# Two loops of a graph network on one core: y's bias seeded into the banks, and the attention turn reordered

### What does this kernel compute?

```python
h = relu(layernorm(x))
# attention: e over the edges and the self-loops
hw = (h @ W).reshape(n, 4, 64)
e = leaky_relu(al_src[src] + al_dst[dst], 0.2)        # al = einsum(hw, a)
alpha = exp(e - segment_max(e)[dst]) / (segment_sum(...)[dst] + 1e-16)
y = segment_sum(hw[src] * alpha, dst) + bias_gat + h @ W_res + b_res
x = x + gamma * (y - mean(y)) * rsqrt(var(y) + 1e-5) + beta
h = relu(layernorm(x))
z = gcn(gcn(h, W1, b1), W2, b2)                       # degree-normalised sums
x = x + where(z >= 0, z, prelu_a * z)
```

### What was edited?

Dense loop: y's bank no longer gets its bias by a matmul of three bf16 rows. From the second group on, VectorE copies the bias into bank 0 when x1 has been added from it, ScalarE into bank 1, and TensorE accumulates on top. GpSimd's `ry` of a group is computed one turn earlier, between `r1` and `r0`.

Attention loop: the programs of VectorE and GpSimd are written out instead of looped, so GpSimd gathers straight from `index` without a staging copy and its wait; the gathers stand between the two powers; TensorE's order is y, then W; y's sum and normalising is done in two halves, the first between the running sums; VectorE's x1 stands in mid-turn, ahead of y's statistics and of `diff`; ScalarE's messages stand ahead of its copies of the transposes.

```diff
 # dense, VectorE, after x1's half h
+    if h == 0:
+        dve.wait_ge(x1_half[0], g + 1)
+        nc.vector.tensor_copy(bank_tiles(0), bias_tiles).then_inc(seeded[0], 1)
 # dense, ScalarE, between zp and n0
+    if runs(i, 3, G):
+        act.wait_ge(x1_half[1], g + 1)
+        nc.scalar.activation(bank_tiles(1), bias_tiles, ACT.Copy).then_inc(seeded[1], 1)
 # dense, TensorE
-    after(pe, x1_half[h], g)
-    nc.tensor.matmul(ps_y[h][:], ones3[:], bias_yc[:]..., start=True, stop=False)
+    if isinstance(g, int) and g == 0:
+        nc.tensor.matmul(ps_y[h][:], ones3[:], bias_yc[:]..., start=True, stop=False)
+    else:
+        pe.wait_ge(seeded[h], g)
 # dense, GpSimd
-    inv_sd(ry[c % 2][:], ssq[c % 2][:], i, 0, ry_ready, eps_d)      # first in the turn, group i - 3
...
+    inv_sd(ry[c % 2][:], ssq[c % 2][:], i, 1, ry_ready, eps_d)      # after r1, group i - 2
 # attention, GpSimd: the turn
-    ry(i - 3); 8 gathers(i); wait for the gathers of i - 1; staging copy(i + 1); rx(i - 4)
+    node 0, source 0; rx(i - 5); node 1, source 1, node 2; ry(i - 3); source 2, node 3, source 3
 # attention, VectorE: the turn
-    softmax, nby, nbx, denominator, sums 0-3, an, x1 moments, ye, vx, y stats, diff, y moments, xg, vy, x1
+    softmax, denominator, nby, nbx, sums 0-1, an+ye half 0, sums 2-3, an+ye half 1, x1 moments, vx, xg, x1,
+    y stats, diff, y moments, vy
 # attention, ScalarE: the turn
-    copies of the transposes(i - 1), exp, messages(i - 2), yn(i - 3), tail(i - 2), n1(i - 5)
+    exp, messages(i - 2), copies of the transposes(i - 1), yn(i - 3), tail(i - 2), n1(i - 5)
 # attention, TensorE
     for n in range(2):
+        after(pe, y_ready, 2 * (g - 1) + n + 1)
+        pe.wait_ge(ht_ready, Q * g + 2 * n + 2)
+        for c in (2 * n, 2 * n + 1):
+            last = node_part(c, True)
+    last.then_inc(l_ready, 1)
+    for n in range(2):
         product(g, n)
-    after(pe, y_ready, g)
-    for c in range(Q):
-        last = node_part(c, True)
-    last.then_inc(l_ready, 1)
```

More of the change, by code:

```diff
@@ L75, in gat_then_gcn_kernel @@
         ones3 = sb(top, "ones3", [3, P], bf16)
+        byc_b = sb(top, "byc_b", [P, D])
         w_all = sb(top, "w_all", [P, K, 2 * D])
@@ L123, in gat_then_gcn_kernel @@
             by_b = sb(st, "by_b", [P, D])
-            byc_b = sb(st, "byc_b", [P, D])
             row1 = sb(st, "row1", [1, D])
@@ L477, in gat_then_gcn_kernel @@
             ssq_ready, yg_ready = sem("ssq_ready"), sem("yg_ready")
+            seeded = [sem(f"seeded{h}") for h in range(2)]
             x1_half = [sem(f"x1_half{h}") for h in range(2)]
@@ L493, in node_rows, with bank_tiles @@
                 return group_rows(nodes, g).rearrange("p t (n d) -> p t n d", n=2)
+            bias_tiles = byc_b[:].unsqueeze(1).broadcast_to([P, HT, D])
+            def bank_tiles(h):
+                return ps_y[h][:].rearrange("p (t d) -> p t d", t=HT)
             @block.sync
@@ L613, in ve_count @@
                     if isinstance(i, int):
-                        before = sum(min(max(i - lag, 0), G) for lag in (3, 3, 0))
-                        return before + sum(0 <= i - lag < G for lag in (3, 3, 0)[:n + 1])
-                    return i * 3 - 6 + n + 1
+                        before = sum(min(max(i - lag, 0), G) for lag in (3, 2, 0))
+                        return before + sum(0 <= i - lag < G for lag in (3, 2, 0)[:n + 1])
+                    return i * 3 - 5 + n + 1
                 def inv_sd(to, var, i, n, s, add):
@@ L641, in step @@
                 def step(i, b):
[L642 to L646, removed]
-                        inv_sd(ry[c % 2][:], ssq[c % 2][:], i, 0, ry_ready, eps_d)
                     if runs(i, 0, G):
@@ L671, in step @@
                         after(pool, r1_ready, g)
-                        inv_sd(r1[c % 2][:], mv1[c % 2][:, :, 1], i, 1, r1_ready, eps)
+                        inv_sd(r1[c % 2][:], mv1[c % 2][:, :, 1], i, 0, r1_ready, eps)
+                    if runs(i, 2, G):
+                        g, c = i - 2, (b - 2) % U
+                        pool.wait_ge(ssq_ready, 2 * g + 2)
+                        after(pool, x1_half[1], g - 1)
+                        after(pool, ry_ready, g)
+                        inv_sd(ry[c % 2][:], ssq[c % 2][:], i, 1, ry_ready, eps_d)
                     if runs(i, 0, G):
@@ L709, in step @@
                                                  bias=bz_col[:, m:m + 1]).then_inc(zp_ready, 1)
+                    if runs(i, 3, G):
+                        g = i - 3
+                        act.wait_ge(x1_half[1], g + 1)
+                        nc.scalar.activation(bank_tiles(1), bias_tiles, ACT.Copy).then_inc(seeded[1], 1)
                     if runs(i, 1, G):
@@ L781, in step @@
                         for h in range(2):
-                            after(pe, x1_half[h], g)
-                            nc.tensor.matmul(ps_y[h][:], ones3[:], bias_yc[:].rearrange("r t d -> r (t d)"),
-                                             start=True, stop=False)
+                            if isinstance(g, int) and g == 0:
+                                nc.tensor.matmul(ps_y[h][:], ones3[:], bias_yc[:].rearrange("r t d -> r (t d)"),
+                                                 start=True, stop=False)
+                            else:
+                                pe.wait_ge(seeded[h], g)
                             pe.wait_ge(h0t_ready, 2 * g + h + 1)
@@ L789, in step @@
                                     last = nc.tensor.matmul(o, h0t[c % 2][:, h * HT + t, k, :], w_sum[:, k, :],
-                                                            start=False, stop=t == HT - 1 and k == K - 1)
+                                                            start=False, stop=t == HT - 1 and k == K - 1,
+                                                            skip_group_check=not (isinstance(g, int) and g == 0))
                             last.then_inc(y_ready, 1)
@@ L931, in gat_then_gcn_kernel @@
                 W1 = D + 4 * H
-                stage = [sb(st, f"stage{b}", [P, 4 * Q], i32) for b in range(2)]
                 hs = [sb(st, f"hs{b}", [P, Q, D]) for b in range(2)]
@@ L988, in gat_then_gcn_kernel @@
                 acc_sent = [sem(f"acc_sent{b}") for b in range(2)]
-                (staged, diff_ready, t_ready, ht_ready, l_ready, d_ready, leaky_ready, low_ready, pair_ready, fwd_ready,
+                (diff_ready, t_ready, ht_ready, l_ready, d_ready, leaky_ready, low_ready, pair_ready, fwd_ready,
                  peak_ready, arg_ready, wt_ready, carry_ready, den_ready, dt_ready, rden_ready, msg_ready, head_ready, acc_ready,
@@ L994, in gat_then_gcn_kernel @@
                     sem("g_" + n) for n in (
-                        "staged diff t ht l d leaky low pair fwd peak arg wt carry den dt rden msg head acc tail an y ystats ymoments vy ry nby "
+                        "diff t ht l d leaky low pair fwd peak arg wt carry den dt rden msg head acc tail an y ystats ymoments vy ry nby "
                         "yn xg x1 x1stats x1moments vx rx rxd nbx n1 init fixgot fixzero fixstep fixturn fixexp fixcopied"
@@ L1037, in _, with edge_index @@
                 def _(pool):
[L1038 to L1047, removed]
+                    def edge_index(c, n):
+                        return flat(index)[:, 4 * c + n:4 * c + n + 1]
@@ L1048, in gather, with gather_source, gather_node @@
+                    def gather_source(i, q, c):
+                        nc.gpsimd.indirect_dma_start(
+                            hs[q][:, c, :], None, halves,
+                            bass.IndirectOffsetOnAxis(edge_index(Q * i + c, 0), 0)).then_inc(hs_got[q], 16)
+                    def gather_node(i, b, c):
                         nc.gpsimd.indirect_dma_start(
                             nd[b][:, c, :, :].rearrange("p n d -> p (n d)"), None, nodes,
-                            bass.IndirectOffsetOnAxis(stage[q][:, 4 * c + 1:4 * c + 2], 0)).then_inc(nd_got[b], 16)
+                            bass.IndirectOffsetOnAxis(edge_index(Q * i + c, 1), 0)).then_inc(nd_got[b], 16)
@@ L1052, in step @@
                     def step(i, b):
+                        q = b % 2
+                        if runs(i, 0, S + 1):
+                            after(pool, x1_ready, i - U + 1)
+                            after(pool, diff_ready, i - 1)
+                            gather_node(i, b, 0)
+                        if runs(i, 0, S):
+                            gather_source(i, q, 0)
+                        if runs(i, 5, S + 1):
+                            g, r = i - 5, (b - 5) % 2
+                            pool.wait_ge(vx_ready, g + 1)
+                            after(pool, nbx_ready, g - 1)
+                            nc.gpsimd.tensor_tensor(rx[r][:], vx[r][:], neg_half[:, 0:Q], ALU.pow).then_inc(rx_ready, 1)
@@ L1053, in step @@
+                        if runs(i, 0, S):
+                            gather_node(i, b, 1)
+                            gather_source(i, q, 1)
```

(90 more changed lines are left out.)

### What does the profiler show before the change?

How to read it: one execution, slowest core, us unless ns; L and a number is a source line. 1 busy time by engine, 2 the same in 40 slices (tenths; PEclk the granted TensorE clock), 3 DMA queues, 4 the chain that set the end, 5 groups by cost and what they waited for, 6 DMA issues and landing times. The chain is left out here.

```text
span 4028.2 us, 66639 instructions
## 1 busy us (share of the span) xinstructions
PE 3225.7 (80%) x14600; PEld 2221.6 (55%) x14600; DVE 3110.5 (77%) x9165; ACT 2355.6 (58%) x6104; POOL 3078.9 (76%) x3513
## 2 busy tenths in 40 slices
PE   4999999999999999999999487777878300177777
PEld 2666666666666666666666366666666200044444
DVE  5888888888888888888888477777777655577776
ACT  2888887887888887878787255555555433211010
POOL 4888888888888888888888366666666377677777
PEclk9999999999999999999999788888888655588888
DMA  3666666666666666666666345555555388777775
GB/s 119 241 239 240 235 237 232 235 242 242 240 240 235 238 241 243 240 227 239 241 235 230 95 156 184 167 184 173 177 174 173 140 282 280 246 253 248 248 243 193
DMA packets 243886, 878.65 MB, mean 218 GB/s; under 512 B 51561, under 2 KB 55499, under 8 KB 218712
## 3 DMA queue, kind: packets, MB, share of 16 engines
q1 hardware_dynamic: 177592, 726.01, 50.4%
q0 software_dynamic: 66208, 151.80, 12.2%
HBM read 312.76 MB, written 568.62 MB: 219 GB/s over the span
## 5 line engine op out<-in xcount | busy, mean ns | idle before, releaser
L789 PE MATMUL ps_y<-w_ya,h0t 128*128 128x256 f32 x3136 | 788.9, 395 | 0.0
L767 PE MATMUL ps_z<-h1t,w 128*128 128x512 f32 x1568 | 705.9, 593 | 0.0
L789 PEld LDWEIGHTS ps_y<-w_ya,h0t 128*128 128x128 f32 x3136 | 568.4, 191 | 152.3 <-issue 89.8
L700 ACT ACTIVATE n<-x,nb,r 128x256 f32<-128x256 f32 x784 | 406.6, 589 | 259.4 <-DVE nb L542 259.3
L554 DVE SCALAR_TENSOR_TENSOR x<-ps_y,ry,nd 128x256 f32<-128x256 f32 x784 | 325.2, 477 | 272.7 <-POOL ry L622 270.3
L654 POOL TENSOR_TENSOR nd<-xg,beta_b 128x512 f32<-128x512 f32 x392 | 490.6, 1273 | 46.3 <-DMA xg<-in_x 46.3
L717 ACT ACTIVATE nd<-xg,nb,r 128x256 f32<-128x256 f32 x784 | 406.8, 590 | 140.5 <-DVE nb L562 140.4
L767 PEld LDWEIGHTS ps_z<-h1t,w 128*128 128x128 f32 x1568 | 283.0, 191 | 281.5 <-issue 281.5
L622 POOL TENSOR_TENSOR r<-ve,neg_half 128x4 f32<-128x4 f32 x392 | 402.6, 1027 | 30.7
L1390 PE MATMUL ps_de<-w_all,ht 128*128 128x256 f32 x784 | 273.6, 525 | 163.7 <-ACT msg L1308 163.7
L1301 ACT ACTIVATE ht<-ps_te 128x512 f32<-128x512 f32 x196 | 106.6, 595 | 401.8 <-PE ps_te L1381 401.8
(11 more groups left out here) (297 smaller groups left out, 7466.5 us busy)
## 6 DMA issues: line engine op xcount, KB each, us to landing
nodes<-nd SPq DMA_DIRECT2D x196, 1024.0 KB, 4.1
xg<-in_x SPq DMA_DIRECT2D x196, 512.0 KB, 6.5
rows<-n SPq DMA_DIRECT2D x196, 512.0 KB, 4.9
out_x<-og SPq DMA_DIRECT2D x196, 512.0 KB, 6.6
partial<-acc SPq DMA_DIRECT2D x49, 544.0 KB
x_slots<-x1e SPq DMA_DIRECT2D x49, 512.0 KB, 2.6
rows<-n1e SPq DMA_DIRECT2D x49, 512.0 KB, 4.6
h1own<-rows SPq DMA_DIRECT2D x49, 512.0 KB, 5.6
```

Source lines behind the costliest of these rows:

```text
L700: last = nc.scalar.activation(n1[c][:, t, 0:D], x1[c][:, t, :], ACT.Relu, bias=nb1[c % 2][:, t:t + 1], scale=r1[c % 2][:, t:t + 1])
L767: last = nc.tensor.matmul(ps_z[m][:], w_12[:, k, m * P:(m + 1) * P], h1t[c % 2][:, k, :, :].rearrange("p t n -> p (t n)"), start=k == 0, s ...
L789: last = nc.tensor.matmul(o, h0t[c % 2][:, h * HT + t, k, :], w_sum[:, k, :], start=False, stop=t == HT - 1 and k == K - 1)
```

### What were the times without the change?

| what | value |
|---|---|
| time, median of three | 4035.53 us |
| the profiled execution: time, span | 4029.92 us, 4028.2 us |
| whole span, busy: PE, DVE, ACT, POOL | 3225.7, 3110.5, 2355.6, 3078.9 us |
| 200 to 2350 us (dense), busy: PE, DVE, ACT, POOL | 2045.9, 1796.5, 1644.6, 1811.9 of 2150 us; granted clock 0.98 |
| 2350 to 3150 us (mostly attention), busy | 634.4, 601.6, 435.9, 507.4 of 800 us; granted clock 0.88 |
| 3300 to 4000 us (the two last loops), busy | 372.1, 468.6, 114.6, 522.6 of 700 us; granted clock 0.72 |

### Faster or slower?

Change in run time: -1.0%.

The kernel after takes 3990.32 us (median of four runs, 3988.49 to 4000.59) beside 4037.2 us before (the three runs of the table above and one more): a ratio of 0.9895, 95% interval 0.987 to 0.9919. It is 1.1% faster: 47 us, about a fifth of the 213 us that were forecast.

A forecast was written before the change was run, and what follows sets the result against it. It took TensorE (95% busy) to bound the dense loop and a circle of waits through ry and the gathers the attention loop: 4035 - 78 (dense) - 135 (attention) = about 3822 us, range 3745 to 3915 us.

The forecast's parts named there:

- the 213 us: Whole kernel: the forecast gain, 78 us from the dense loop and 135 us from the attention loop.
- Dense: Dense loop, 196 turns: removing two bias matmuls a turn was to save 0.4 us a turn, 78 us in all.
- the earlier ry pays for VectorE's extra copy: Dense loop: VectorE's 1.41 us wait for ry in each turn was to make room for one more 128x512 copy.
- The engine that was to hold the gain down: Dense loop: GpSimd, with under 1 us to spare a turn, was to limit the gain to 0.4 us.
- the old circle: Attention loop before: ry waits for VectorE, eight gathers stand behind ry, VectorE waits 4.26 us for them; turn 18.36 us.
- five of the eight gathers moved ahead of ry: Attention loop, GpSimd: one of the changes expected to remove VectorE's 4.26 us wait; no separate size given.
- a turn near 15.6 us: Attention loop: estimated turn after the change, set by a new circle (y, W, messages, copies of the transposes, y again).
- The 3822 us: Whole kernel: the predicted time, 4035 - 78 - 135 us.
- the gain of 135 us: Attention loop: 49 turns, each 2.75 us shorter, were to save 135 us.
- The way to the slower side: Dense seeds add 0.6 us a turn, attention wins only 0.5 us a turn: 4128 us; chance of slower 0.05.

### Why was the prediction right for the dense loop and wrong for the attention loop?

The main cause of the measured outcome: the dense loop became 89 us shorter, as forecast, and the attention loop, which was to become 135 us shorter, became 49 us longer. In the attention loop two things went wrong. `ry`, GpSimd's small power that VectorE needs to normalise y, was put behind five gathers; and TensorE's granted clock fell to half again and again, behind waits that the new order made, so that the product for y took 12.1 us in the place of 6.5. Runs show both: moving ry ahead of three of those gathers took 54 us off, and filling TensorE's wait as well took another 137 us off.

| kernel | time, us | attention, us (48 turns) | granted clock there |
|---|---|---|---|
| before | 4037 | 859.5 | 0.88 |
| after | 3990 | 908.5 | 0.73 |
| after, ry moved ahead of three gathers | 3936 | 851.2 | 0.80 |
| after, 24 unread products in TensorE's gap | 3987 | 899.5 | 0.96 |
| after, both | 3906 | 827.6 | 1.00 |
| after, ry moved and 12 unread products | 3800 | 722.5 | 1.00 |

- **Dense, right.** The forecast counted 0.3 us for each of the two bias products of a turn, let the other engines take some of it, and came to 0.4 us a turn, 78 us. From the first x1 to the last, 195 turns took 2145 us before and 2058 us after: 0.45 us a turn. With the dense part alone the kernel took 3934 us. It was also right that the earlier ry pays for VectorE's extra copy: VectorE's wait for ry fell from 270 to 23 us over the loop. The engine that was to hold the gain down was not the one named: the forecast named GpSimd, but VectorE is now busy for 98% of the stretch and GpSimd for 91%. That the size came out so well is in part luck. The seeds (the bias copied into y's banks) and the earlier ry were not run apart, so each one's share is open.
- **Attention, the old circle: right.** In the old turn the gathers stood behind ry, and VectorE waited for them ahead of `diff`, its subtraction of the gathered rows: 171 us over the loop before, 20 us after.
- **Attention, five of the eight gathers moved ahead of ry: the first step that failed.** It was counted as gain alone. But the first gather waits for x1, VectorE's sum of x and the normalised y, which frees the gather's buffer; x1, five gathers, GpSimd's two powers, y's sums and x1 again are a new circle of 18.3 us, hardly less than the old turn. It showed in every third turn of the kernel after, as 3.4 us of waiting for ry, and in nearly every turn once the clock was held up by the 24 products. Moving ry ahead of three gathers, one change of order, took 54 us off the kernel.
- **Attention, "a turn near 15.6 us": the second step that failed, and the larger.** The forecast named the circle that sets this turn (y, W, messages, copies of the transposes, y again), but took TensorE's times from a turn of the kernel before (14.3 us without its wait), in which y's product ran at full clock, and showed no working for the 15.6 us. What the sum left out is what the waits on that circle do to the clock. The change put ScalarE's copies behind its messages, and TensorE waits for them up to 2.9 us a turn, where it waited 0.25 us before. With ry moved, this was the only wait of TensorE over 1 us in the turn: after it the granted clock was 0.50, y's product took 12.1 us instead of 6.5, and the turn 20 us instead of 15. Filling the wait with products that nothing reads took another 137 us off.
- **The 3822 us: met by another kernel, and partly by luck.** With ry moved and 12 unread products the turn took 15.05 us and the kernel 3800 us. So the order of work allows such a turn. But the gain of 135 us was counted from one turn of 18.36 us, where the mean before was 859.5 / 48 = 17.9 us: from there a turn of 15.6 us is worth 110 us.
- **Why the kernel before did not suffer as much.** There TensorE waited some 3 to 4 us a turn for ScalarE's messages, and the clock was 0.88. But the slow records fell on W's product (529 ns on average, y's 412), right behind that wait. At a clock of 1.00 throughout, in the run with ry moved and 12 unread products, they take 385 and 412 ns, so y's product lost nothing before. After the change y's records take 588 ns and W's 445, and the softmax waits for y. By these rows the change moved the stretch of half clock onto the path that sets the turn; no run put the order of y and W back.
- **The two costs hide each other.** The 24 products alone gave 4 us, the move of ry alone 54 us, the move with 12 products 191 us. With ry late no turn behind the first few got under 18.3 us, even with the clock held up, and VectorE's late start makes TensorE wait 0.7 to 1.4 us for y's sum, behind which the clock fell in seven of the turns. The length of the 24 products (5.4 us, twice the gap) takes back part of what the clock gives: with ry moved, 24 take 3906 us and 12 take 3800 us.
- **The way to the slower side** that was named, seeds lengthening the dense turn, did not happen: TensorE waited 3.1 us for VectorE's seed over the whole loop. That way also took a gain of 0.5 us for the attention turn; the turn lost 1.0 us.

The Trainium skill's page "TensorE: Matmul & The Clock Gate", section "HAM oscillation — how this bites in real kernels", tells of a loop in which the products of each turn wait for a transfer and the clock drops to its lower level in every turn, and advises a restructuring that keeps the engine busy. This case's traces agree, with waits for ScalarE and VectorE in the place of a transfer: 1.00 in the turns before the wait, 0.50 after it, and a mean of 1.00 when the wait was filled.

Open: a version without useless work, for instance with copies and messages taken in turns on ScalarE, or with a fifth `nd` buffer, was not tried. Nor were the other parts of the attention change (the staging copy dropped, the programs written out, y's sum in halves) run apart. How short the wait has to be for the clock to hold was not found: turns with a wait of 1.5 us both kept it and lost it.

### What carries over to other kernels?

When a reordering removes waits, ask of each product on the new path what its engine does before it, and what the product would cost at half the clock; here, behind a wait of 2.9 us ahead of the product that everything else needs, a turn took 20 us instead of 15. And when work is moved ahead of a small operation that another engine needs, follow what that work itself waits for: it can close a new circle as long as the old one. A cheap test for a loss of clock is to fill the gap with products that nothing reads, sized by a measured product and no longer than the gap. And count a gain per turn from the mean turn, not from one.

### What did the runs show of the hardware that was not expected?

- TensorE's granted clock fell after a single wait of 2.93 us in a turn that was otherwise full (y's column blocks 3.03 us instead of 1.64), and with only a gap of 0.71 us left it stayed at 1.00 over 600 us. Between the two the runs show both: waits of 1.0 to 1.5 us were followed by half clock in some turns and by full clock in others.
- An fp32 product of 128x128 by 128 columns shows as two records and took 0.22 us at full clock (24 of them 5.4 us).
- A gather of 128 rows kept GpSimd for 0.95 to 1.74 us, with 0.3 us between neighbours; the longest, 1.74 us, overlapped VectorE's `diff` in the turn shown.
